# A transformer layer on one core: order of evictions in the attention loop, reciprocals between block transposes, split adapters, a separate place for the last operand

### What does this kernel compute?

```python
def lora_linear(x, W, b, Bm, Am):
    out = einsum('bld,od->blo', x, W) + b
    upd = einsum('blr,or->blo', einsum('bld,rd->blr', x, Bm), Am)
    return out + 0.5 * upd                      # ALPHA / RANK = 8 / 16

def attention(x):                               # 16 heads of 32
    q, k, v = (split(lora_linear(x, W, b, B, A)) for W, b, B, A in qkv)
    attn = softmax(einsum('bhqd,bhkd->bhqk', q, k) * 32 ** -0.5, axis=-1)
    out = merge(einsum('bhqk,bhkd->bhqd', attn, v))
    return lora_linear(out, Wo, bo, Bo, Ao)

def ffn(x):
    h = silu(x @ w_gate) * (x @ w_up)
    return sparsify_2to4(h) @ w_down            # of each 4 neighbours, the 2 of largest magnitude stay

x = x + attention(layernorm(x))
x = x + ffn(layernorm(x))
```

### Which lines change?

- In the loop, a function `leaving` names the projected tile that leaves its bank at units 0, 4, 8 and 12, and ScalarE and VectorE take that first in the unit. The fourth slot projects q and k before v. Row maxima stand at units 1, 6, 9 and 13 (before: 2, 6, 10, 14); the fetch of the maxima row is at unit 11 (12). q and k parts have three places (two).
- The copy of the sums leaves ScalarE: VectorE transposes the bank in blocks of 32 x 32, takes the reciprocal of one column of each block (the 32 columns are equal), and transposes it back, spread out. Before, ScalarE copied the sums and VectorE took the reciprocal of all 512 columns in two parts.
- Statistics of the next batch's x are taken in the fourth slot of the batch before, and x is normalised in the slot after that; before, both were in the first slot. For the first batch they are taken in two halves.
- The adapters are split into high and low parts too, and their product is three fp32r matmuls (before one float32 matmul); the head's order is another, with the maxima of group 0 among the projections of q, k and v.
- gu_lo of the first slice moves from GpSimd to VectorE (two parts; the other two were there before).
- The last step of the feed-forward masks in two halves of the columns, and its split operand has a place of its own (last_hT_hi, last_hT_lo).

```diff
-MAX_UNIT, MAX_T_UNIT = 2, 12
-RECIP_AT = ({5: 0, 7: 1}, {11: 0, 13: 1}, {5: 0, 7: 1}, {5: 0, 7: 1})
-NORM_AT = (8, 15, 8, 8)
-O_LO_AT = ({10: (1,)}, {}, {10: (2,), 13: (1,)}, {10: (1,)})
-BN_AT, AGGR_AT = {1: 0, 3: 1, 4: 2, 9: 3}, 11
-NORMALISE_AT = ({12: 0, 13: 1, 15: 2}, {1: 3})
-LN_AT = {0: (0, 1), 4: (2, 3)}
+MAX_UNITS, MAX_T_UNIT = (1, 6, 9, 13), 11
+SUM_UNIT, RECIP_UNIT, NORM_UNIT = 4, 6, 7
+O_HI_AT = ({9: (1,)}, {}, {9: (2,), 11: (1,)}, {9: (1,)})
+O_LO_AT = ({10: (1,)}, {}, {10: (2,), 14: (1,)}, {10: (1,)})
+BN_AT, AGGR_AT = {2: (0,), 3: (1,), 14: (2, 3)}, 15
+NORMALISE_AT = {3: (0,), 10: (1,), 11: (2,), 14: (3,)}
+BN0_AT, AGGR0_AT, NORMALISE0_AT = {2: (0, 1), 3: (2, 3)}, 3, {7: (0,), 10: (1,), 11: (2,), 14: (3,)}
+LN_AT = {3: (0, 1, 2), 7: (3,)}
...
-    first = {0: ("v", TT * b + 2), 1: ("o", TT * (b - 1)), 2: ("o", TT * (b - 1) + 2), 3: ("v", TT * (b + 1))}[slot]
+    first = (("v", TT * b + 2), ("o", TT * (b - 1)), ("o", TT * (b - 1) + 2), ("v", TT * (b + 1)))[slot]
     if (first[0] == "o" and b == 0) or (first[0] == "v" and first[1] >= NT):
         own = (None, None)
     else:
         own = (first, (first[0], first[1] + 1))
     qk = (("q", n + 3), ("k", n + 3)) if n + 3 < NG else (None, None)
-    return tuple(a or t for a, t in zip(own + qk, tail))
+    return tuple(a or t for a, t in zip(qk + own if slot == GROUPS - 1 else own + qk, tail))
+
+
+def leaving(n, u):
+
+    if u % GH:
+        return None
+    return windows(n)[u // GH - 1] if u else windows(n - 1)[KK - 1] if n else ("k", 2)
...
-        qk_parts = [sb(f"qk_parts{i}", 112 + 8 * i, [4, L], F32R) for i in range(2)]
+        qk_parts = [sb(f"qk_parts{i}", 112 + 8 * i, [4, L], F32R) for i in range(3)]
...
+        recip_col = sb("recip_col", 206.875, [L // HD])
...
+        last_hT_hi = sb("last_hT_hi", 64, [J, L], F32R)
+        last_hT_lo = sb("last_hT_lo", 72, [J, L], F32R)
...
-            def lora(m, c):
-                at = 32 * m
-                return nc.tensor.matmul(ps_lora[m][c][:], lora_raw[at:at + RANK, 0, c * P:(c + 1) * P],
-                                        lora_raw[at:at + RANK, 1, :], start=True, stop=True)
+            def lora(m, c, term):
+
+                at = slice(32 * m, 32 * m + RANK)
+                b, a = ((lora_hi, lora_hi), (lora_hi, lora_lo), (lora_lo, lora_hi))[term]
+                mm = nc.tensor.matmul(ps_lora[m][c][:], b[at, 0, c * P:(c + 1) * P], a[at, 1, :], start=term == 0,
+                                      stop=term == 2)
+                if term == 2:
+                    mm.then_inc(lora_ready[m], 1)
...
+            def lora_qk(c):
+
+                for term in range(3):
+                    for m in range(2):
+                        lora(m, c, term)
+
+            def lora_vo(m, c):
+
+                if c >= 2:
+                    pe.wait_ge(lora_done[m], c - 1)
+                elif m == 3:
+                    pe.wait_ge(lora_done[2], c + 3)
+                for term in range(3):
+                    lora(m, c, term)
+
+
+            pe.wait_ge(lora_lo_done, 1)
+            for c in range(2):
+                lora_qk(c)
             pe.wait_ge(consts_ready, 3)
             for t in range(TT):
-                if t == 2:
-                    lora_pair(0, 1)
-                if t >= 2:
-                    pe.wait_ge(ln_done, t - 1)
-                transpose_x(0, t, ps_pj[t % 2])
-            lora_pair(0, 2)
-            pe.wait_ge(lora_done[0], 2)
-            lora_pair(0, 3)
+                transpose_x(0, t, ps_ln0[t])
+            for c in range(2, KT):
+                pe.wait_ge(lora_done[0], c - 1)
+                pe.wait_ge(ln_done, c - 1)
+                lora_qk(c)
             pe.wait_ge(ln_done, TT)
             for m in range(2):
                 for c in range(KT):
                     pe.wait_ge(w_lo_done[m], c + 1)
                     project_q(("qk"[m], 0), c)
+
             pe.wait_ge(lora_done[0], KT)
             pe.wait_ge(lora_done[1], KT)
-            for m in range(2):
+            for c in range(KT):
+                project_q(("q", 1), c)
+                lora_vo(2, c)
+                if c == 1:
+                    maxima(0, 0)
+            for c in range(KT):
+                project_q(("k", 1), c)
+                if c == 0:
+                    maxima(0, 1)
+            maxima(0, 2)
+            for c in range(2):
+                lora_vo(3, c)
+            pe.wait_ge(w_lo_done[2], KT)
+            for c in range(KT):
+                project_v(("v", 0), c)
+            maxima(0, 3)
+            for c in range(KT):
+                project_v(("v", 1), c)
+            transpose_max(0)
+            for c in range(2, KT):
+                lora_vo(3, c)
+            for key in (("q", 2), ("k", 2)):
                 for c in range(KT):
-                    project_q(("qk"[m], 1), c)
-                    if m == 0 and c < KT - 1:
-                        lora_pair(2, c)
-                    if m == 1 and c == 1:
-                        pe.wait_ge(lora_done[2], 2)
-                        lora_pair(2, KT - 1)
-            for m in (2, 3):
-                pe.wait_ge(lora_done[m], KT)
-            pe.wait_ge(w_lo_done[2], KT)
-            for t, key in enumerate((("v", 0), ("v", 1), ("q", 2), ("k", 2))):
-                maxima(0, t)
-                if t == TT - 1:
-                    transpose_max(0)
-                for c in range(KT):
-                    project(key, c)
+                    project_q(key, c)
+
+            pe.wait_ge(lora_done[3], KT)
...
-                    if u == GH and n:
+                    if u == SUM_UNIT and n:
 
                         sums(n - 1)
-                    if slot == 1 and u in LN_AT:
-
-                        for t in LN_AT[u]:
-                            if n + 1 < NG:
-                                pe.wait_ge(m_done, TT * (n + 1) + 1 + u // GH)
-                            transpose_x(b + 1, t, ps_ln[t % 2])
-                    if u % GH == MAX_UNIT:
+                    if u in MAX_UNITS:
                         ahead, t = maxima_at(n, u)
                         if ahead < NG:
-                            if u < GH and slot == 1:
-                                pe.wait_ge(ln_done, TT * (b + 1) + 2)
-                            if u // GH == 1:
-                                if slot == 1:
-                                    pe.wait_ge(ln_done, TT * (b + 2))
-                                if n:
-                                    pe.wait_ge(sum_kept, n)
+                            if slot == 1 and u // GH in (1, 2):
+                                pe.wait_ge(ln_done, TT * (b + 1) + 2 + u // GH)
+                            if u // GH == 1 and n:
+                                pe.wait_ge(sum_kept, n)
                             maxima(ahead, t)
                     if slot == 1 and u == 2 * GH:
                         pe.wait_ge(ln_done, TT * (b + 2))
@@ -595,6 +624,12 @@
                     if key and u % GH in PROJECT_AT:
                         for c in PROJECT_AT[u % GH]:
                             project(key, c)
+                    if slot == 1 and u in LN_AT:
+
+                        for t in LN_AT[u]:
+                            if n + 1 < NG:
+                                pe.wait_ge(m_done, TT * (n + 1) + 2 + u // GH)
+                            transpose_x(b + 1, t, ps_ln[t])
...
-            def gu_lo_part(s, j):
-                pool.wait_ge(gu_hi_done[j], s + 1)
-                nc.gpsimd.tensor_tensor(gu_lo[:, j], gu_raw[:, j], gu_hi[:, j].bitcast(F32), ALU.subtract)\
-                    .then_inc(gu_lo_done[j], 1)
...
+            pool.wait_ge(lora_hi_done, 1)
+            nc.gpsimd.tensor_tensor(lora_lo[:], lora_raw[:], lora_hi[:].bitcast(F32), ALU.subtract)\
+                .then_inc(lora_lo_done, 1)
+            for i in range(2):
+                inverse_deviation(0, slice(2 * i, 2 * i + 2))
+            weight_lo(0, range(2))
+            weight_lo(1, range(1))
+            weight_lo(0, range(2, 3))
+            weight_lo(1, range(1, 2))
+            weight_lo(2)
...
-            def keep_sum(n):
-                act.wait_ge(sum_ready, n + 1)
-                if n:
-                    act.wait_ge(o_norm, n)
-                hi_of(recip[:], (ps_sum_last if n == NG - 1 else ps_sum)[:]).then_inc(sum_kept, 1)
...
-                    if u == 0 and n + 2 < NG:
-                        k_hi(n + 2)
-                    if u == 12 and n + 3 < NG:
-                        q_hi(n + 3)
-                    if slot == 0 and u in (4, 8):
-                        keep_v(TT * b + 1 + u // KT)
-                    if n == GROUPS * LAST + 1 and u == 12:
-                        keep_up(0)
-                    if n == GROUPS * LAST + 2 and u == 12:
-                        keep_up(1)
-                    if n == NG - 1 and u in (0, 4):
-                        keep_up(2 + u // 4)
+                    key = leaving(n, u)
+                    if key and key[0] == "q":
```

(231 more changed lines are left out.)

90 lines of the change are left out of this document (40 added, 50 removed).

### What did one profiled run look like?

The page is one execution under the profiler, slowest core; times in us unless marked ns, Lnnn a source line. Parts: engine busy times, 40 slices in busy tenths (PEclk is TensorE's granted clock), DMA queues, the critical chain, the costliest instruction groups (busy, mean ns, idle before and its releaser), DMA issues.

```text
span 1005.7 us, 11908 instructions
## 1 busy us (share of the span) xinstructions
PE 946.3 (94%) x4400; PEld 666.7 (66%) x4400; DVE 645.3 (64%) x720; ACT 364.6 (36%) x589; POOL 306.4 (30%) x241
## 2 busy tenths in 40 slices
PE   7988889998999999799899999999999999999997
PEld 3554445554555555356778788888888888888886
DVE  5567867786778668874775665456545655566436
ACT  2335645555554455463322231311322223222120
POOL 3426766775667556877100000000000000000000
PEclk9999999999999999899999999999999999999999
DMA  6412323352335235521110210100201002010112
GB/s 230 110 59 64 106 64 85 84 148 64 85 84 148 64 85 146 149 83 42 51 54 1 77 49 1 42 0 22 63 1 42 1 1 84 1 42 0 42 43 84
DMA packets 27288, 65.40 MB, mean 65 GB/s; under 512 B 4768, under 2 KB 5024, under 8 KB 25440
## 3 DMA queue, kind: packets, MB, share of 16 engines
q1 hardware_dynamic: 26592, 64.25, 22.7%
q10 hardware_dynamic: 640, 0.39, 0.1%
HBM read 31.99 MB, written 7.34 MB: 39 GB/s over the span
## 4 chain that ended last, share of the span: by engine, by line
PE 74%; DVE 12%; POOL 6%; issue 3%; ACT 3%; DMA 1%; POOLq 0%; SPq 0%; ACTq 0%; DVEq 0%
PE bank L354 13%; PE bank L355 12%; PE bank L356 12%; PE max_banks L354 9%; PE max_banks L356 9%; PE max_banks L355 9%; POOL p_sum L744 5%; DVE neg_max L1013 5%; PE bank L503 3%; PE bank L471 3%; PE max_banks L485 2%; DVE recip L1033 2%; PE max_banks L517 1%; DVE x_in L992 1%; DVE xnT_lo L998 1%
## 5 line engine op out<-in xcount | busy, mean ns | idle before, releaser
L879 ACT ACTIVATE probs<-bank 128x512 f32<-128x512 f32 x256 | 151.4, 597 | 121.6 <-PE bank L471 105.8
L1013 DVE TENSOR_REDUCE neg_max<-max_banks 128x4 f32<-128x2048 f32 x64 | 146.1, 2284 | 54.2 <-PE max_banks L485 53.6
L744 POOL TENSOR_TENSOR p_sum<-p_sum,probs 128x512 f32<-128x512 f32 x128 | 171.1, 1357 | 24.6 <-ACT probs L879 23.8
L744 POOL TENSOR_TENSOR p_sum<-probs 128x512 f32<-128x512 f32 x64 | 80.7, 1284 | 111.0 <-PE max_banks L517 83.6
L471 PE MATMUL bank<-stack 97*128 97x512 f32 x256 | 107.6, 425 | 1.1 <-ACT probs L879 1.0
L757 ACT ACTIVATE hT_hi<-h 128x2048 fp32r<-128x2048 f32 (+1 forms) x19 | 30.9, 1644 | 144.5 <-PE bank L356 94.5
L1161 DVE TENSOR_TENSOR h<-max_banks,silu 128x512 f32<-128x512 f32 x30 | 20.7, 691 | 91.6 <-PE max_banks L356 91.6
L354 PE MATMUL max_banks<-xn2T_hi,gu_hi 128*128 128x512 f32 x192 | 75.3, 392 | 2.7 <-ACT silu L918 2.7
L471 PEld LDWEIGHTS bank<-stack 97*128 97x128 f32 x256 | 47.9, 189 | 44.7 <-ACT probs L879 18.7
L1033 DVE RECIPROCAL recip<-recip 128x256 f32<-128x256 f32 x32 | 55.5, 1741 | 32.4 <-ACT recip L757 32.4
L356 PE MATMUL max_banks<-xn2T_hi,gu_lo 128*128 128x512 f32 x192 | 75.4, 393 | 0.0
(11 more groups left out here) (152 smaller groups left out, 1986.9 us busy)
## 6 DMA issues: line engine op xcount, KB each, us to landing
stack<-qk_parts SPq DMA_DIRECT2D x192, 128.0 KB, 2.4
gu_raw<-w_gu_in SPq DMA_DIRECT2D x16, 512.0 KB, 3.6
x_in<-x_in SPq DMA_DIRECT2D x8, 512.0 KB, 5.1
x_res<-x_in SPq DMA_DIRECT2D x16, 256.0 KB, 3.0
dn_raw<-w_down_in SPq DMA_DIRECT2D x4, 1024.0 KB, 4.9
x_dram<-x_res SPq DMA_DIRECT2D x12, 256.0 KB, 2.2
x_in<-x_dram SPq DMA_DIRECT2D x6, 512.0 KB, 8.2
y<-x_dram SPq DMA_DIRECT2D x3, 1024.0 KB, 4.8
```

Source lines behind the costliest of these rows:

```text
L744: nc.gpsimd.tensor_tensor(p_sum[:, j, :], a, probs[:, kt % 2, j, :], ALU.add)\
L879: nc.scalar.activation(probs[:, kt % 2, j, :], ps_s[u % 2][:], ACT.Exp, scale=SCALE)\
L1013: nc.vector.tensor_reduce(neg_max[:, n % 2, t:UNITS:TT], max_banks[:], AX.X, ALU.max, negate=True)\
```

### How fast was the old version?

| | before |
|---|---|
| time, median of 3 runs | 1004.95 us (1004.86 to 1005.44) |
| profiled execution: its time / its span | 1007.54 us / 1005.7 us |
| TensorE (PE) busy | 946.3 us, 94% |
| VectorE (DVE) busy | 645.3 us, 64% |
| ScalarE (ACT) busy | 364.6 us, 36% |
| GpSimd (POOL) busy | 306.4 us, 30% |
| granted TensorE clock, mean | 0.988 |

### What was predicted before the run?

TensorE, 94% busy, was taken to set the end; 17 us from the loop, 3 from the head and 2 from the last step sum to 22 us, so 983 us, range 970 to 997.

### Did it help?

The edit saved 3.3% of the run time.

The changed kernel takes 971.89 us (median of 4 runs, 971.15 to 973.52) against 1005.2 us before (4 runs, 1004.86 to 1006.76): the ratio is 0.9668, with a 95% interval of 0.9651 to 0.9685. That is 33.3 us less.

A forecast was written before the change was run, and what follows sets the result against it.

The forecast's parts named there:

- four kinds of wait: Attention loop: TensorE's waits of 8.2, 7.3, 6.1 and 4.5 us, 26.1 us in all; two thirds, 17 us, expected back.
- the lighter VectorE: Attention loop: two reciprocals of 1741 ns per group give way to two block transposes and a 16-column reciprocal; no separate gain.
- The 5.8 us wait: Loop stretch from 400 us: a single TensorE wait, with GpSimd busy 25.00 of 30 us; its two gu_lo parts leave it.
- Head and last step: Head: group 0 maxima between projections, about 3 us; last step in two halves, about 2 of 4.8 us idle.
- The rival that was named: Loop, unit 4: VectorE waits for GpSimd's additions, slipping about 1 us in each of 15 groups: 1015 us; slower 0.09.

### Why was the prediction right on the whole, and where it fell short?

**The main cause of the gain.** The kernel went from 1005.2 to 971.9 us, 33.3 us less, mainly since TensorE waits less for the other engines. Between the two profiles its idle time fell from 59.4 to 32.7 us, 16.1 us of it in the attention loop and 7.1 us at the entry of the feed-forward; its busy time fell by 9.8 us, 5.4 us in the head and 4.6 us at that entry, while in the loop it stayed at 381 us. No single part of the change does it. The largest of those tried alone is the short reciprocal (one column of each block of 32, between two block transposes on VectorE): alone on the old kernel it took 14.6 us off (989.3 against 1003.9 us beside it); between the profiles the attention loop was 10.9 us shorter and what follows it about 5 us. With TensorE's transposes in feed-forward steps 1 and 2 put back into one block the changed kernel took 979.1 us, 6 to 7 us more; with v's place in the fourth slot put back 978.1 us, 6 us more. The head gave some 5 us and the last step 1.9 us. These figures are not to be added up blindly: the old reciprocals put back into the changed kernel cost 11 to 12 us in their old places (983.0 us, so that the rest of the change gave 20.9 us without the short ones) and 60 us in a row at unit 6 (1031.8 us), so the parts hang together. The new places of the maxima and of the statistics, the third place for q and k, the move of gu_lo, the head and the last step were not put back one by one; what is said of them is read from the traces.

**Direction and range.** The prediction was 983 us, between 970 and 997, and faster. The measured 971.9 us lies in the range, near its fast end: 22 us were forecast and 33.3 came. The difference of 11.3 us is about what the entry of the feed-forward gave.

**The step that failed: the entry of the feed-forward had no term.** The prediction said that the gain had to come from the loop, the head and the last step. Between the last sums and feed-forward step 4 there were 11.7 us more. The list of TensorE's waits before had them: 2.7 us on the first silu, since ScalarE's copy of the last sums stood ahead of it, and four of about 1 us on the low part of the transposed x, a pair in each of two steps (3.9 us). With one of 0.5 us these are all of the 7.1 us that TensorE waited there; after the change it waited for nothing. The change touched both places (the excerpt of the diff leaves out the lines of the transposes): the copy of the sums went to VectorE, and two transposes, one tile of the down product, two transposes, three tiles of the down product came in the place of two tiles, four transposes, two tiles. With that, each pair of transposes has a down tile behind it (12 matmuls, 2.8 us), which covers the copy and the subtraction that the bank waits for. The runs bear this out: with the old order of the transposes back, the four waits came back and the feed-forward took 6.5 us more; with ScalarE's copy back, the wait of 2.7 us did. The other 4.6 us are busy time for the same 642 matmuls up to step 4: where the waits stood, a part of them ran slower. Behind the wait on the silu, 24 gate and up matmuls took 7.3 us at a granted clock of 0.77 (481.37 to 488.69 us); after the change they took 5.7 us at 1.00.

**The loop: the right size for partly wrong reasons.** Forecast were 17 us of four kinds of wait (26.1 us), and 16.0 came. Of the four kinds 9.5 us were left, so 16.6 us went. Two kinds went altogether: v's copy, which had stood behind the exponential (7.3 us), and the one of 5.8 us on the bank of the sums. The two that were to fall by the new places of the maxima and the statistics fell little: those on the low parts of q and k from 8.2 to 6.7 us, those on the transposed x from 4.5 to 2.8 us, and those ahead of its transposes grew from 0.7 to 3.6 us. That the loop came out at 16.0 us all the same is partly luck: two waits that the prediction did not count, of 2.2 us on x_res and 2.4 us ahead of a transpose, went too, and others grew by some 5 us. The old order with short reciprocals has 4.1 us on q and k, less than the change: it was the reciprocals that held these evictions up, more than the places of the maxima. The prediction named the lighter VectorE but gave it no term of its own.

**The 5.8 us wait.** The prediction put it down to GpSimd's gu_lo parts. That fits: with the short reciprocals alone, and gu_lo still on GpSimd, a wait of 5.7 us stayed. With the old reciprocals in their old places in the changed kernel, gu_lo off GpSimd, it was gone. In the trace of before, the wait ends with a reduction on VectorE that stood behind a multiplication of 9.0 us, which ended 0.5 us after an unbroken run on GpSimd; the gu_lo part was the last 2.3 us of that run. Moving gu_lo alone was not run, so of the other changes around it none is excluded.

**Head and last step.** Forecast were 3 and 2 us. The last step gave 1.9 us. The head gave 6.9 us between the two profiles, but two other runs with the old head came to the first scores at 58.6 us instead of 60.9 us, and four others with the new one at 54.5 to 55.5 instead of 54.0 us; the means (59.4 of three, 54.8 of five) make it 4.6 us. The maxima did what was forecast in part: waits of 1.5 and 2.4 us around the maxima went from the head, and one of 1.8 us came right behind the first scores. The adapters, forecast to cost TensorE the same, cost a little less: 14.5 us of busy time before, 12.9 us after (11.6 to 12.9 in the five runs with the new head). Which part of the new head gave how much stays open. The product of the split adapters did not speed up the start: TensorE's first matmul came at 9.6 us, where it waits for the low part of the adapters from GpSimd, and had come at 4.2 us.

**The rival that was named** (VectorE stands still at unit 4 until the sums come, and evictions slip by about 1 us in each group: 1015 us) did not come about. VectorE did wait 17.7 us for the sums over 14 groups, but TensorE waited for that copy for 0.2 us in all. A slow outcome did exist nearby, for another reason: with two long reciprocals in a row at unit 6 the kernel took 1031.8 us.

### What carries over to other kernels?

Walk the list of the bottleneck engine's waits to its end and ask of each, stage by stage, whether a line of the diff touches its cause; here small waits at a border of two stages, with the slower matmuls beside them, made a third of the gain (11.7 of 36.4 us between the profiles). Shortening an operation on an engine that is not the bottleneck pays where it stands in the list ahead of a bank's release, and whether a new order pays can hang on it: with two old reciprocals in a row (3.4 us) at one unit the changed kernel took 60 us more, with 1.7 us at each of two units 11 to 12 us more. Where an engine needs two passes of help (here a copy and a subtraction behind each pair of transposes), put a block of independent matmuls between the pairs; without that the changed kernel took 6 to 7 us more.

### What did the runs show of the hardware?

One VectorE operation, o_raw times recip with both operands in SBUF, takes 0.69 us alone. Before the change one of them took 9.01 us while GpSimd ran without a gap; VectorE's row and the GpSimd rows of that time, in the timeline of before, and the PE wait that followed:

```profile
407.11 9.97 POOL L744 TENSOR_TENSOR p_sum<-p_sum,probs 128x512 f32<-128x512 f32 x8
...
413.38 9.01 DVE L1038 TENSOR_TENSOR o_raw<-o_raw,recip 128x512 f32<-128x512 f32 x1
...
417.05 2.51 POOL L711 TENSOR_TENSOR x_res<-x_res,bo_sb 128x512 f32<-128x512 f32 x2
...
419.51 2.34 POOL L716 TENSOR_TENSOR gu_lo<-gu_raw,gu_hi 128x1024 fp32r<-128x1024 f32 x1
...
424.75 1.94 PE L517 MATMUL max_banks<-p_sum,ones 128*32 128x512 f32 x8 [5.76 <-DVE neg_max L1013]
```

VectorE ended at 422.39 us, 0.54 us after GpSimd's run did (421.85 us). The Trainium skill, page "SBUF — State Buffer", section "SBUF: two separate sides", says that VectorE and GpSimd share a pair of ports as an exclusive lock and that the loser blocks; an operation of VectorE with two SBUF inputs is named among those that want it, against GpSimd operations that read SBUF, as those in the rows do. The trace agrees, and shows that the operation can stand outside over several GpSimd instructions in a row. The same operation took at most 1.42 us after the change and 1.79 us with the old reciprocals in their old places, and 9.39 us with the short reciprocals alone.

The lower clock made waits dearer than they look. With the reciprocals in a row TensorE waited 38.8 us longer than in the changed kernel and was busy 21.2 us longer with the same number of matmuls, at a mean granted clock of 0.965 against 0.991.
